# Windowed attention of a macaron block: strips of 32 queries by 64 keys in place of 64 by 96

### What is the reference?

```python
def local_attention(q, k, v):            # w = WINDOW = 32
    bq, bk, bv = (t.reshape(b, h, nw, w, d) for t in (q, k, v))
    def look(t):
        p = jnp.pad(t, ((0, 0), (0, 0), (1, 0), (0, 0), (0, 0)))
        return jnp.concatenate([p[:, :, :nw], p[:, :, 1:]], axis=3)
    bk2, bv2 = (look(bk), look(bv))
    ...
    mask = (it < jb) | (it > jb + w) | (jb == -1)
    sim = jnp.einsum('bhwie,bhwje->bhwij', bq, bk2) * QK_SCALE
    sim = jnp.where(mask, -jnp.finfo(sim.dtype).max, sim)
    attn = jax.nn.softmax(sim, -1)
    out = jnp.einsum('bhwij,bhwje->bhwie', attn, bv2)
...
for i in range(DEPTH):                   # 6; run twice
    x = attn_layer(shift_tokens(x), Wqkv[i], q_scale[i], k_scale[i], Wo[i]) + x
    x = ffn_layer(shift_tokens(x), ...) + x
```

### What was edited?

A strip is 32 queries by 64 keys, four to a unit. Score products go from 8 of 64x96 to 16 of 32x64, on tiles of 64 rows by 32 columns. The probabilities of two heads stand side by side in 128 columns, so that one transpose turns both: two a unit in place of four. The transposed probabilities have one head on partitions 0 to 63 and one on 64 to 127; the value products go from 8 with a depth of 96 to 16 with a depth of 64. Two of the eight operand blocks a head pair needs are read straight from `vt`, the others from `vs`, filled for two units at once by eight transfers. The rows of the output weights are loaded in the new order, by four transfers. In the steady part TensorE's waits for the value products stand ahead of the last transpose of the queries and keys.

```diff
-STRIP = 64
+STRIP = 32
+STRIPS = P // STRIP
-        pt = sb("pt", [P, 2, HU, P])
+        pt = sb("pt", [P, 2, 2, P])
-        vs = sb("vs", [P, VR, 2, HU, DH])
+        vs = sb("vs", [P, VR, 3, 2, DH])
...
+            def value_strips(s, landed):
+                now, back = slice(s, s + 2), slice((s + UT) % VR, (s + UT) % VR + 2)
+                for r in range(2):
+                    lo, hs = 64 * r, slice(2 * r, 2 * r + 2)
+                    sp.dma_start(vs[lo:lo + WIN, now, 0], vt[P - WIN:P, back, hs]).then_inc(landed, 16)
+                    sp.dma_start(vs[lo + WIN:lo + SKEYS, now, 0], vt[0:STRIP, now, hs]).then_inc(landed, 16)
+                    sp.dma_start(vs[lo:lo + SKEYS, now, 1], vt[STRIP:3 * STRIP, now, hs]).then_inc(landed, 16)
+                    sp.dma_start(vs[lo:lo + SKEYS, now, 2], vt[64 - lo:P - lo, now, hs]).then_inc(landed, 16)
...
-                    sp.wait_ge(z["v_read"], (L + L0) * UNITS + (j + 1))
-                    sp.dma_start(vs[0:WIN, s, 0], vt[P - WIN:P, (s + UT) % VR]).then_inc(z[f"v_strips_{s % UT}"], 16)
-                    sp.dma_start(vs[WIN:SKEYS, s, 0], vt[0:STRIP, s]).then_inc(z[f"v_strips_{s % UT}"], 16)
-                    sp.dma_start(vs[0:SKEYS, s, 1], vt[WIN:P, s]).then_inc(z[f"v_strips_{s % UT}"], 16)
+                    if j % 2 == 1 or (part != "last" and j >= UNITS - UT - 2):
+                        sp.wait_ge(z["v_read"], (L + L0) * UNITS + (j + 1))
+                    if j % 2 == 1:
+                        value_strips((j - 1) % VR, z[strips_of(j, 0)])
...
                     for r in range(2):
-                        for b, st in ((0, 0), (1, 1), (0, 1), (1, 0)):
+                        for st, b in ((st, b) for st in range(STRIPS) for b in range(2)):
                             q0s, h0 = STRIP * st, 64 * b
                             mm = pe.matmul(scores[q0s:q0s + STRIP, b, r, :], ...)
...
-                    for h in range(HU):
-                        mm = pe.transpose(ps[0:SKEYS, 5, h * P:(h + 1) * P], prob[:, n % 2, h, :], ident[:, :])
+                    for b in range(2):
+                        mm = pe.transpose(ps[:, 5, b * P:(b + 1) * P], prob[:, n % 2, 2 * b:2 * b + 2, :].rearrange("p r j -> p (r j)"), ident[:, :])
...
                     for m in range(4):
+                        if m == 3 and part == "steady":
+                            products_free(L, j, part)
...
-                    for r in range(HU // 2):
-                        for st in range(2):
-                            for b in range(2):
-                                h = 2 * r + b
-                                mm = pe.matmul(ps[64 * b:64 * b + 64, 6, 256 + r * P + st * STRIP:256 + r * P + (st + 1) * STRIP],
-                                               vs[0:SKEYS, n, st, h, :], pt[0:SKEYS, n % 2, h, st * STRIP:(st + 1) * STRIP],
+                    for b in range(2):
+                        for st in range(STRIPS):
+                            for r in range(2):
+                                rows = slice(64 * r, 64 * r + 64)
+                                v = vt[rows, n, 2 * r + b, :] if st == 2 * r + 1 else vs[rows, n, {0: 0, 2: 1}.get(st, 2), b, :]
+                                mm = pe.matmul(ps[rows, 6, 256 + b * P + st * STRIP:256 + b * P + (st + 1) * STRIP],
+                                               v, pt[rows, n % 2, b, st * STRIP:(st + 1) * STRIP],
                                                start=True, stop=True, skip_group_check=True)
...
-                    nc.scalar.copy(pt[0:SKEYS, n % 2].rearrange("p a t -> p (a t)"), ps[0:SKEYS, 5, :]).then_inc(z["pt_read"], 1)
+                    nc.scalar.copy(pt[:, n % 2].rearrange("p b t -> p (b t)"), ps[:, 5, 0:2 * P]).then_inc(z["pt_read"], 1)
```

More of the change, by code:

```diff
@@ L374, in window_stack @@
         L0 = k * DEPTH
-        WQ, WV, WO, SC, WFF = 16, 16, 16, 16 * 6, 16 * 12
+        WQ, WV, WO, SC, WFF, VS = 16, 16, 16 * 4, 16 * 6, 16 * 12, 16 * 8
         heads_qk = lambda t: t.rearrange("p (q h d) -> p q h d", q=2, h=HU)
@@ L394, in tile_no, with strips_of @@
             return (L + L0) * TILES + (k + t + 1)
+        def strips_of(j, lag):
+            return f"v_strips_{(j - lag) // 2 % 4}"
         def strips_in(L, j, lag):
-            return ((L + L0) * (UNITS // UT) + ((j - lag) // UT + 1)) * 48
+            return ((L + L0) * (UNITS // 8) + ((j - lag) // 8 + 1)) * VS
         def tokens_in(L, tile):
@@ L444, in output_weights @@
             def output_weights(L):
-                sp.dma_start(w_o[:, :, :], i["L0_ffn_Wo"][bass.ds(L, 1)].rearrange("a (c p) n -> p (a c) n", p=P)).then_inc(z["wo_in"], 16)
+                src = i["L0_ffn_Wo"][bass.ds(L, 1)].rearrange("a (u r b d) n -> r d (a u) b n", r=2, b=2, d=DH)
+                for r, b in ((0, 0), (0, 1), (1, 0), (1, 1)):
+                    sp.dma_start(w_o[64 * r:64 * r + 64, b::2, :], src[r, :, :, b]).then_inc(z["wo_in"], 16)
             def attention_scales(L):
@@ L614, in feed_forward, with products_free @@
                     mm.then_inc(z["down_ready"], 1)
+            def products_free(L, j, part):
+                live, had, done = clock(L, j, part)
+                pe.wait_ge(z["pt_read"], done(LAG_O))
+                pe.wait_ge(z[strips_of(j, LAG_O)], strips_in(L, j, LAG_O))
+                pe.wait_ge(z["v_read"], done(LAG_V) if live(LAG_V) else (L + L0 + 1) * UNITS)
+                if had(LAG_O, 1):
+                    pe.wait_ge(z["ot_read"], done(LAG_O, 1))
             def slot(L, j, part):
@@ L687, in slot @@
                     n = (j - LAG_O) % 8
[L688 to L692, removed]
-                    for r in range(HU // 2):
-                        for st in range(2):
-                            for b in range(2):
-                                h = 2 * r + b
-                                mm = pe.matmul(ps[64 * b:64 * b + 64, 6, 256 + r * P + st * STRIP:256 + r * P + (st + 1) * STRIP],
-                                               vs[0:SKEYS, n, st, h, :], pt[0:SKEYS, n % 2, h, st * STRIP:(st + 1) * STRIP],
+                    if part != "steady":
+                        products_free(L, j, part)
+                    for b in range(2):
[5 more added lines that the diff above has]
+                                               v, pt[rows, n % 2, b, st * STRIP:(st + 1) * STRIP],
                                                start=True, stop=True, skip_group_check=True)
@@ L723, in slot @@
                     if had(LAG_V, UT):
-                        act.wait_ge(z[f"v_strips_{n % UT}"], strips_in(L, j, LAG_V + UT))
+                        act.wait_ge(z[strips_of(j, LAG_V + UT)], strips_in(L, j, LAG_V + UT))
                     nc.scalar.copy(vt[:, n], ps[:, 6, 0:256].rearrange("p (h d) -> p h d", h=HU)).then_inc(z["v_read"], 1)
@@ L731, in slot @@
                     for h in range(HU):
-                        e = nc.scalar.activation(prob[:, n % 2, h, :], scores[:, h % 2, h // 2, :], ACT.Exp, scale=inv[:, n % 4, h:h + 1],
-                                                 bias=nmx[:, n % 2, h:h + 1], accum_out=sums[:, n % 2, h:h + 1])
+                        at = 2 * (h % 2) + h // 2
+                        e = nc.scalar.activation(prob[:, n % 2, at, :], scores[:, h % 2, h // 2, :], ACT.Exp, scale=inv[:, n % 4, h:h + 1],
+                                                 bias=nmx[:, n % 2, h:h + 1], accum_out=sums[:, n % 2, at:at + 1])
                     e.then_inc(z["exped"], 1)
```

### Where does the old version spend its time?

The page is one execution under the profiler, slowest core; times in us unless marked ns, Lnnn a source line. Parts: engine busy times, 40 slices in busy tenths (PEclk is TensorE's granted clock), DMA queues, the critical chain, the costliest instruction groups (busy, mean ns, idle before and its releaser), DMA issues. The chain is left out here.

```text
span 5065.6 us, 141545 instructions
## 1 busy us (share of the span) xinstructions
PE 4828.9 (95%) x46192; PEld 3060.8 (60%) x46192; DVE 3798.8 (75%) x8349; ACT 3584.9 (71%) x10731; POOL 3573.6 (71%) x4474
## 2 busy tenths in 40 slices
PE   7999999999999998799999997999999999999997
PEld 4666666666666665344444444666666666666664
DVE  5888888788888786276666636888878788788885
ACT  4888888888888886123333335888888888888885
POOL 6988888888889885221222108888888888888884
PEclk8999999999999998599999988999999999999998
DMA  2122121221212211100000002122122221222211
GB/s 76 47 57 54 44 62 49 55 56 43 62 48 54 56 45 32 20 1 5 3 3 3 3 1 75 45 58 53 46 61 49 56 54 44 61 50 56 54 43 33
DMA packets 296784, 217.40 MB, mean 43 GB/s; under 512 B 81996, under 2 KB 293576, under 8 KB 295112
## 3 DMA queue, kind: packets, MB, share of 16 engines
q1 hardware_dynamic: 296008, 207.74, 16.3%
HBM read 40.83 MB, written 1.05 MB: 8 GB/s over the span
## 5 line engine op out<-in xcount | busy, mean ns | idle before, releaser
L541 POOL TENSOR_TENSOR inv<-ssm,neg_half 128x8 f32<-128x8 f32 x768 | 1365.4, 1778 | 118.5 <-DVE ssm L860 55.0
L555 POOL TENSOR_TENSOR rot<-t 128x256 f32<-128x256 f32 x1536 | 1123.3, 751 | 331.9 <-DVE t L849 263.2
L732 ACT ACTIVATE prob<-ps,nmx,inv 128x96 f32<-128x96 f32 x3072 | 1288.2, 434 | 55.0 <-DVE nmx L846 43.3
L628 PE MATMUL ps<-w_qkv,xs 128*128 128x512 f32 x1536 | 874.5, 652 | 58.6 <-issue 28.9
L835 DVE TENSOR_REDUCE mx<-ps 128x4 f32<-128x384 f32 x768 | 424.8, 553 | 375.9 <-PE ps L655 373.5
L1384 ACT ACTIVATE ptl<-ps_l 128x1024 f32<-128x1024 f32 (+1 forms) x288 | 280.0, 977 | 546.9 <-PE ps_l L1249 444.4
L732 ACT ACTIVATION_READ_ACCUMULATOR prob<-ps,nmx,inv 128x1 f32 x3072 | 632.5, 206 | 0.0
L725 ACT COPY vt<-ps 128x256 f32<-128x256 f32 x768 | 286.3, 373 | 465.9 <-PE ps L666 454.6
L819 DVE TENSOR_TENSOR t<-ps,tab_s 128x256 f32<-128x256 f32 x1536 | 573.8, 413 | 38.3 <-issue 31.1
L827 DVE TENSOR_TENSOR prob<-prob,rec 128x384 f32<-128x384 f32 x768 | 562.8, 733 | 26.4
L716 ACT ACTIVATE sq<-ps 128x512 f32<-128x512 f32 x768 | 472.7, 616 | 109.3 <-PE ps L628 107.9
(11 more groups left out here) (188 smaller groups left out, 8047.6 us busy)
## 6 DMA issues: line engine op xcount, KB each, us to landing
vs<-vt SPq DMA_DIRECT2D x768, 96.0 KB, 2.2
vs<-vt SPq DMA_DIRECT2D x768, 64.0 KB, 2.0
vs<-vt SPq DMA_DIRECT2D x768, 32.0 KB, 1.8
xs<-x_a SPq DMA_DIRECT2D x384, 32.0 KB, 1.9
w_qkv<-in_L_ffn_Wqkv SPq DMA_DIRECT2D x48, 256.0 KB, 3.9
w_qkv<-in_L_ffn_Wqkv SPq DMA_DIRECT2D x48, 128.0 KB, 3.1
w_o<-in_L_ffn_Wo SPq DMA_DIRECT2D x12, 512.0 KB, 4.4
w<-in_L_ffn_W SPq DMA_DIRECT2D x12, 341.0 KB
```

The costliest lines, as they stand in the source:

```text
L541: nc.gpsimd.tensor_tensor(inv[:, n % 4], ssm[:, n % 2], neg_half[:, 0:2 * HU], ALU.pow).then_inc(z["inv_ready"], 1)
L555: nc.gpsimd.tensor_tensor(rot[:, n % 4, half[w]], t1[:, n % 2, half[w]], t2[:, n % 2, half[w]], ALU.add).then_inc(z["rotated_" + w], 1)
L628: pe.matmul(ps[:, j % 2, :], xs[:, j // UT % 2, :], w_qkv[:, 0:2, u * 256:(u + 1) * 256], start=True, stop=True).then_inc(z["qk_ready"], 1)
L732: e = nc.scalar.activation(prob[:, n % 2, h, :], scores[:, h % 2, h // 2, :], ACT.Exp, scale=inv[:, n % 4, h:h + 1], bias=nmx[:, n % 2, h: ...
```

### What were the times without the change?

| | before |
|---|---|
| time, median of 3 runs | 5066.45 us (5065.05 to 5066.81) |
| span of the profiled execution | 5065.6 us |
| busy: TensorE (PE) | 4828.9 us, 95% |
| busy: VectorE (DVE) | 3798.8 us, 75% |
| busy: ScalarE (ACT) | 3584.9 us, 71% |
| busy: GpSimd (POOL) | 3573.6 us, 71% |
| score products (L655) | 64 rows of keys' depth, 64 queries by 96 keys |
| probability transposes (L676) | 3072 passes, 465.2 us |
| value products (L697) | 12288 passes, 527.1 us |
| copy of the transposed probabilities (ACT L762) | 768 of 96x512, 600 ns each |
| transfers vs<-vt | 3 x 768 of 96, 64 and 32 KB, 1.8 to 2.2 us to landing |

### What happened to the run time?

Run time went up by 3.3%.

| | after |
|---|---|
| time, median of 4 runs | 5232.60 us (5231.48 to 5234.17) |
| before, in the same comparison | 5065.94 us |
| ratio | 1.0332, 95% interval 1.0319 to 1.0345 |
| span of the profiled execution | 5230.7 us |

The kernel is slower by 167 us. The first part of the page after shows the busy time, share of the span and instructions of each engine.

The account below looks back on a forecast made before the run. TensorE was taken to bound the windowed layers: 0.22 us saved in transposes, 0.03 in scores, 0.05 lost in value products, net 0.20 us times 768, 154 us, to about 4912; predicted 4905 us with shorter mask passes, range 4790 to 5050.

Parts of the forecast that it names:

- TensorE sets the pace in the windowed layers: Windowed layers, 1000 to 1900 us: TensorE busy 881 of 900 us, GpSimd 771, ScalarE 747, VectorE 737.
- off the path: Work taken from ScalarE (copy of 256 columns for 512, shorter exponentials) and VectorE (256 for 384) was not to count.
- Two probability transposes in place of four: Probability transposes: four cost 0.44 us, two cost half, so 0.22 us saved a unit.
- The scores: Score products: four rounds of 64 columns for four of 96, perhaps 0.1 us saved, less issue; 0.03 us taken.
- the same columns, twice the loads and issues: Value products: 32 passes of 32 columns for 16 of 64, again on two tiles; 0.05 us lost a unit.
- it is the columns that cost, not the issue: Score passes before: four in flight, started within about 0.02 us, the fifth not begun 0.1 us after the first.
- The strongest way to a loss: Small passes, 0.031 us each in scores, 0.038 in value products: 0.33 us a unit lost, about 5320 us; slower 0.14.
- two to three slots in hand: Value transfers: they double their pieces, yet have two to three slots of time to spare.
- The sum: TensorE's net change in starts per slot: 0.20 us a unit saved, 768 times, 154 us.
- the shorter mask: Mask passes get shorter; included in the predicted 4905 us, with no size of their own given.

### Why was the prediction wrong?

A gain of about 160 us was forecast, and 167 us were lost. The main cause is the value products, the probabilities times the values: in each slot (TensorE's work on one unit of 128 tokens by four heads) they take 0.44 us more, 331 us over both stacks. Each of their 32 passes now loads 64 weight columns and streams only 32, and the load, not the stream, sets the time from one pass of a tile to the next. (A tile is a part of TensorE's array; passes on different tiles overlap in these traces.)

Two runs show it. With the weights of each pass cut to 32 columns, and twice the passes on twice the tiles, the value products fell from 1.05 to 0.70 us and the kernel from 5232.6 to 5050.4 us. With the streaming columns doubled instead, they took 1.08 us and the kernel 5237.4.

All that was saved (probability transposes, scores and mask, 281 us) is 50 us less than this. The other 118 us of the loss stand at two waits, by the trace: 78 us in the query and key transposes, where TensorE waits for a copy by ScalarE, and 40 us in the projections, where it waits for the output weights.

The steps of the prediction, point by point, with differences averaged over slots from 200 to 1850 us:

- That TensorE sets the pace in the windowed layers held: after the change it is busy 863 of 900 us (from 1000 to 1900 us), and the time grew though GpSimd, VectorE and ScalarE all became less busy. But ScalarE was not off the path throughout, as the last point shows.
- Two probability transposes in place of four were to save 0.22 us a slot; they saved 0.218.
- The scores, in 32 passes on eight tiles in place of 16 on four, were to save 0.03 us, as the issue of more passes might eat most of the gain. They saved 0.10: 32 passes go out in 0.39 us, eight at once, so issue did not hold them. Their weights are 32 columns wide and their stream 64, and a tile's passes start 0.056 us apart, at the pace of the stream.
- The step that failed is the value products, "the same columns, twice the loads and issues", taken as 0.05 us lost: 0.44 was lost. The rule "it is the columns that cost, not the issue" was read from score passes that streamed 96 columns over 64 of weights, and carried to passes that stream 32 over 64. There it is the other side of the pass that costs.
- The strongest way to a loss was named as small passes that don't overlap better than before, at about 0.038 us each in the value products, for 5320 us. In the value products that is nearly what came (0.033 us each), though not for a cost of passes: with 64 narrower passes they took 0.70 us, 0.011 each. In the scores it did not come.
- That the value transfers double their pieces, "yet have two to three slots in hand", held as to the slots: TensorE shows no wait for them. (The packets of all transfers rose from 296784 to 457304, by half.) It overlooked what stands behind them in the same queue: for the output weights TensorE waited 51.1 us in the ten layers that are not the first of a stack, and 5.6 us before. Behind each of these waits of 4.6 to 5.6 us the output projection ran at a granted clock of 0.50 and took 3.57 us, where it took 1.86 before. With these weights brought by one transfer in place of four the kernel took 5215.8 us, 17 less; why the rest of the wait stayed is open, with the value transfers ahead in the queue as the likely cause.
- Not foreseen at all: with 0.22 us of transposes gone, and the wait moved ahead of the last query and key transpose, TensorE comes to the wait for ScalarE's copy of the values before the copy is done. In slots without a feed-forward step 0.28 us a slot went there, 0.11 us averaged over all. Half of what the probability transposes saved went back into this wait, by the trace; no run took it away.

The sum had -0.20 us a slot. With 0.44 for 0.05 in the value products alone, and the larger gain of the scores, it would have been +0.12; the steps with the two waits add 0.11 and 0.07 and the shorter mask takes 0.05 off: +0.25, as measured in these slots. (Over all slots it is +0.22, as the first layer of each stack has little of the waits.)

The load's length could be read before. In the trace of the kernel before, from 1000 to 1500 us, a matmul's load of 128 weight columns lasts 190 ns and one of 64 lasts 134 to 137, a difference of about 0.056 us for 64 columns (the loads of the transposes, 141 ns for 128 columns, are off this line):

```profile
L697 PEld LDWEIGHTS ps<-pt,vs 96*64 96x64 f32 x1555 | 53.3, 137 | 16.4 <-issue 16.4
L683 PEld LDWEIGHTS ps<-ident,rot 128*128 128x128 f32 x392 | 45.9, 141 | 0.0
...
L655 PEld LDWEIGHTS ps<-qkt 64*64 64x64 f32 x1568 | 37.0, 134 | 15.7 <-issue 15.7
L666 PEld LDWEIGHTS ps<-w_qkv,xs 128*128 128x128 f32 x196 | 29.5, 190 | 11.9 <-issue 0.4
```

A round is one pass on each of the two tiles. 16 rounds of 0.056 us are 0.90 us, and the old value products, 8 rounds in 0.61 us, have 0.61 - 8 x 0.056 = 0.16 us around them. Together this is an estimate of 1.06 us, and 1.05 was measured; the passes of a tile start 0.058 us apart. By the Trainium skill (TensorE: Matmul & The Clock Gate, section LDWEIGHTS (loading the stationary operand)) a load's time goes with the weights' columns alone, at 1.2 columns a ns. For 64 columns this gives 53 ns, an estimate from the page's figure; by the difference above the matmul loads of this trace have about 56.

### What carries over to other kernels?

When matmuls are cut smaller, cost both sides of each pass: in these float32 runs a pass on one tile takes the longer of the stream (its moving columns) and the weight load (its stationary columns). Cutting the moving side below the stationary side saved nothing, as the load stayed; cutting the weights to 32 columns as well, on twice the tiles, brought 182 us back. And look at what the removed work had covered: a copy behind it can become the new wait, and so can a transfer behind new ones in its queue.

### What did the runs show of the hardware?

Loads of different tiles run side by side: with four tiles of 64 rows by 32 columns 64 value passes, each with its own load of 107 ns, took 0.70 us in all, 0.011 us each. Within one tile the load hides behind the stream of the pass before, and the stream behind the load: with 64 weight columns, 32 and 64 moving columns took 1.05 and 1.08 us for the same 32 passes, and in both a tile's passes start 0.058 us apart. With 32 weight columns and 32 moving ones it is 0.033 us.

A wait of TensorE for one transfer cost twice here: behind each wait of 4.6 to 5.6 us for the output weights the granted clock was 0.50, the 1.2 GHz level, and the same 16 passes took 3.57 us in place of 1.86.
